# Third LayerNorm on GpSimd inside the second attention, token sums on GpSimd, and a later rounding sum in a 4-bit feed-forward

## The edit

The third LayerNorm's fold, power, normalisation and modulation go to GpSimd for batches 0 to 5, inside the loop over the second attention's residual adds. For batches 6 and 7 GpSimd folds and takes the power after the last add, and VectorE normalises and modulates in the feed-forward's second step. `h` is now modulated along the free axis with two further broadcasts, so TensorE and ScalarE do 16 more small products and four more copies ahead of the weights, and the two transposes of each pair, ScalarE's normalisation and its modulation are gone. The tokens' first subtraction goes from VectorE to GpSimd. The activations' subtraction moves to the next step, and with it GpSimd's part, the transposes, the down projection and the add move one step on. The scale's lower bound comes from a memset tile, in `scalar_tensor_tensor` in place of `tensor_scalar`. ScalarE's order within a step changes.

```diff
@@ -315,7 +315,7 @@
 
         def pe_ln_transpose(pe, s, L):
             pe.wait_ge(s_id, 2)
-            pe.wait_ge(mod[L]["bc_read"], 2)
+            pe.wait_ge(mod[L]["bc_read"], 6)
             pe.sem_inc(s["xn_free"], 2)
             with pe.Fori(0, NB // 4) as i:
                 for c in range(4):
@@ -1662,23 +1662,83 @@
                 xs = x[:, b * TPB:(b + 1) * TPB, :]
                 pool.tensor_tensor(xs, xs, b_y[b % 2].rearrange("p (t e) -> p t e", t=TPB), op=ALU.add)\
                     .then_inc(m["added"], 1)
+                if 0 <= b - 1 < LN3_TURNS - 1:
+                    ln3_fold(pool, b - 1, TPB)
+                    pool_ln3_root(pool, b - 1, TPB)
+                    pool_ln3_normalise(pool, b - 1)
+                    ln3_modulate(pool, b - 1)
...
+        LN3_TURNS = NB - 1
+        LN3_FOLD = 8
+
+        def ln3_fold(eng, turn, tiles_):
+
+            f, n = ffn, LN3_FOLD * turn
+            ts = slice(TPB * turn, TPB * turn + tiles_)
+            eng.wait_ge(ln[3]["stat"], ln[3]["stat0"] + TPB * turn + tiles_)
+            mean_e, var_e, mean_o, var_o = (stats[:, ts, i] for i in (1, 2, 4, 5))
+            mean2, mean, diff, varsum, sq, quarter, var = (lnt[:, i, ts] for i in range(7))
+            eng.tensor_tensor(mean2, mean_e, mean_o, op=ALU.add).then_inc(f["fold"], 1)
+            eng.tensor_tensor(diff, mean_e, mean_o, op=ALU.subtract).then_inc(f["fold"], 1)
+            eng.tensor_tensor(varsum, var_e, var_o, op=ALU.add).then_inc(f["fold"], 1)
+            eng.wait_ge(f["fold"], n + 3)
+            eng.tensor_scalar(mean, mean2, 0.5, None, ALU.mult).then_inc(f["fold"], 1)
+            eng.tensor_tensor(sq, diff, diff, op=ALU.mult).then_inc(f["fold"], 1)
+            eng.tensor_scalar(varsum, varsum, 1.0 / P, EPS, ALU.mult, ALU.add).then_inc(f["fold"], 1)
+            eng.wait_ge(f["fold"], n + 6)
+            eng.tensor_scalar(quarter, sq, 0.25, None, ALU.mult).then_inc(f["fold"], 1)
+            eng.wait_ge(f["fold"], n + 7)
+            eng.tensor_tensor(var, varsum, quarter, op=ALU.add).then_inc(f["fold"], 1)
+
+        def pool_ln3_root(pool, turn, tiles_):
+            ts = slice(TPB * turn, TPB * turn + tiles_)
+            pool.wait_ge(ffn["fold"], LN3_FOLD * (turn + 1))
+            pool.tensor_tensor(lnt[:, 7, ts], lnt[:, 6, ts], half[:, ts], op=ALU.pow).then_inc(ffn["root"], 1)
+
+        def pool_ln3_normalise(pool, b):
+            pool.wait_ge(ffn["root"], b + 1)
+            for t in range(TPB * b, TPB * b + TPB):
+                pool.tensor_scalar(h[:, t, :], x[:, t, :], lnt[:, 1, t:t + 1], lnt[:, 7, t:t + 1],
+                                   ALU.subtract, ALU.mult).then_inc(ffn["xhat"], 1)
+
...
+        def ln3_modulate(eng, b, nb=1):
+            f = ffn
+            hb = h[:, TPB * b:TPB * (b + nb), :].rearrange("p (b t) e -> p b t e", t=TPB)
+            spread = lambda kind: bc[:, b:b + nb, kind, :].unsqueeze(2).to_broadcast([P, nb, TPB, P])
+            eng.wait_ge(f["xhat"], TPB * (b + nb))
+            eng.tensor_tensor(hb, hb, spread(2), op=ALU.mult).then_inc(f["scaled"], nb)
+            eng.wait_ge(f["scaled"], b + nb)
+            eng.tensor_tensor(hb, hb, spread(1), op=ALU.add).then_inc(f["h"], nb)
+
+        def dve_ln3_tail(dve):
+            dve_ln3_normalise(dve, NB - 2)
+            dve_ln3_normalise(dve, NB - 1)
+            ln3_modulate(dve, NB - 2, 2)
+
...
+        def h_pair(t):
+            return h[:, 2 * t:2 * t + 2, :].rearrange("p t e -> p (t e)")
...
             def q_T(t):
                 pe.wait_ge(f["hq"], t + 1)
-                pe.wait_ge(f["hT"], min(t + 3, NPAIR))
-                if t:
-                    pe.wait_ge(f["qT"], f["qT0"] + t)
+                if t >= 2:
+                    pe.wait_ge(f["qT"], f["qT0"] + t - 1)
                 for n in range(2):
-                    mm = pe.transpose(F_QT[:, n * P:(n + 1) * P], hq[t % 2][:, n * P:(n + 1) * P], ident[:])
+                    mm = pe.transpose(F_QT[t % 2][:, n * P:(n + 1) * P], hq[t % 2][:, n * P:(n + 1) * P], ident[:])
                 mm.then_inc(f["qT_mm"], 1)
 
...
-            x_T(0)
-            h_back(0)
-            for s in range(NPAIR + 4):
-                if s + 1 < NPAIR:
-                    x_T(s + 1)
-                if 0 <= s - 1 < NPAIR:
+            for s in range(1, NPAIR + 4):
+                if s - 1 < NPAIR:
                     q_T(s - 1)
                     gate_up(s - 1)
-                if s + 1 < NPAIR:
-                    h_back(s + 1)
-                if 0 <= s - 3 < NPAIR:
-                    a_T(s - 3)
-                    down(s - 3)
+                if 0 <= s - 4 < NPAIR:
+                    a_T(s - 4)
+                    down(s - 4)
 
...
-            act.wait_ge(f["ready"], 2)
-            normal(0)
-            normal(1)
-            modulate(0)
+            act.wait_ge(f["base"], 1)
             for s in range(NPAIR + 4):
-                if s + 1 < NPAIR:
-                    modulate(s + 1)
-                if s + 2 < NPAIR:
-                    normal(s + 2)
                 if 0 <= s - 1 < NPAIR:
                     q_T(s - 1)
                 if s < NPAIR:
                     h_magic_(s)
+                if 0 <= s - 1 < NPAIR:
+                    silu(s - 1)
+                if 0 <= s - 4 < NPAIR:
+                    a_T(s - 4)
                 if 0 <= s - 2 < NPAIR:
                     a_magic(s - 2)
-                if 0 <= s - 1 < NPAIR:
-                    silu(s - 1)
-                if 0 <= s - 3 < NPAIR:
-                    a_T(s - 3)
 
         AB, HB = slice(0, PW // QB), slice(PW // QB, NBK)
 
@@ -1959,20 +1974,26 @@
                 xt = x[:, 2 * t:2 * t + 2, :]
                 dve.tensor_tensor(xt, F_Y, xt, ALU.add).then_inc(f["added"], 1)
 
-            dve.wait_ge(ln[3]["root"], ln[3]["root0"] + 1)
-            dve.scalar_tensor_tensor(nmr, lnt[:, 1, :], -1.0, lnt[:, 7, :], ALU.mult, ALU.mult).then_inc(f["ready"], 1)
-            for s in range(NPAIR + 4):
-                h, a, q = s, s - 2, s % 4
-                with_h, with_a = h < NPAIR, 0 <= a < NPAIR
-                n = (1 if with_h else 0) + (1 if with_a else 0)
-                if n:
+            def a_sum(t):
+                dve.wait_ge(f["a_magic"], t + 1)
+                if t >= 2:
+                    dve.wait_ge(f["aq"], t - 1)
+                dve.tensor_tensor(f_sum[t % 2], f_magic[t % 2], f_norm[t % 2], ALU.subtract).then_inc(f["a_sum"], 1)
+
+            dve.wait_ge(f["base"], 2)
+            for s in range(NPAIR + 5):
+                h_, a, q = s, s - 2, s % 4
+                with_h, with_a = h_ < NPAIR, 0 <= a < NPAIR
+                if with_h or with_a:
                     cols = slice(0 if with_a else PW // QB, NBK if with_h else PW // QB)
                     if with_h:
-                        dve.wait_ge(f["h_mm"], h + 1)
+                        dve.wait_ge(f["h"], h_ + 1)
                         if s >= 4:
                             dve.wait_ge(f["hq"], s - 3)
-                        dve.tensor_reduce(f_max[q][:, HB], blocks_of(F_H), AX_X, ALU.max, apply_absolute_value=True)\
+                        dve.tensor_reduce(f_max[q][:, HB], blocks_of(h_pair(h_)), AX_X, ALU.max, apply_absolute_value=True)\
                            .then_inc(f["max"], 1)
+                    if 0 <= s - 3 < NPAIR:
+                        a_sum(s - 3)
                     if with_a:
                         dve.wait_ge(f["silu"], f["silu0"] + a + 1)
                         if a >= 2:
@@ -1986,38 +2007,34 @@
                                           apply_absolute_value=True).then_inc(f["max"], 1)
                     done = min(s + 1, NPAIR) + max(0, min(s - 1, NPAIR))
                     dve.wait_ge(f["max"], done)
-                    dve.tensor_scalar(f_scale[q][:, cols], f_max[q][:, cols], 1.0 / 6.0, 1e-12, ALU.mult, ALU.max)\
+                    least = f_floor.to_broadcast([P, cols.stop - cols.start])
+                    dve.scalar_tensor_tensor(f_scale[q][:, cols], f_max[q][:, cols], 1.0 / 6.0, least, ALU.mult, ALU.max)\
                        .then_inc(f["inv"], 1)
                     dve.wait_ge(f["inv"], 2 * s + 1)
                     dve.reciprocal(f_inv[q][:, cols], f_scale[q][:, cols]).then_inc(f["inv"], 1)
                     dve.wait_ge(f["inv"], 2 * s + 2)
                     if with_h:
-                        dve.scalar_tensor_tensor(blocks_of(h_norm[h % 3]), blocks_of(F_H), SHRINK, widen(f_inv[q][:, HB]),
-                                                 ALU.mult, ALU.mult).then_inc(f["h_norm"], 1)
+                        if h_ >= 3:
+                            dve.wait_ge(f["hq"], h_ - 2)
+                        dve.scalar_tensor_tensor(blocks_of(h_norm[h_ % 3]), blocks_of(h_pair(h_)), SHRINK,
+                                                 widen(f_inv[q][:, HB]), ALU.mult, ALU.mult).then_inc(f["h_norm"], 1)
                     if with_a:
-                        if a >= 2:
```

(78 more changed lines are left out.)

## The program it belongs to

```python
def fp4_quant_dequant(x):                      # BLOCK = 16
    xb = x.reshape(shape[:-1] + (shape[-1] // BLOCK, BLOCK))
    scale = jnp.max(jnp.abs(xb), axis=-1, keepdims=True) / 6.0
    scale = jnp.maximum(scale, jnp.float32(1e-12))
    xn = xb / scale
    idx = jnp.searchsorted(_MID, jnp.abs(xn))
    return (_GRID[idx] * jnp.sign(xn) * scale).reshape(shape)

def _L1_ffn_ref(x, w_gate, w_up, w_down):      # 128 -> 352 -> 128
    gate, y = fp4_linear(x, w_gate), fp4_linear(x, w_up)
    return fp4_linear(jax.nn.silu(gate) * y, w_down)

h = _layernorm(x) * (1 + ca) + sa
x = x + ga * _L1_attn_ref(h, ...)              # block-sparse attention, the "second attention"
h = _layernorm(x) * (1 + cb) + sb              # the "third LayerNorm", counted from zero
x = x + gb * _L1_ffn_ref(h, ...)
```

## Baseline

| | before |
|---|---|
| median of 3 runs | 498.19 us |
| profiled execution: its own time | 493.57 us |
| profiled execution: span | 491.5 us |
| TensorE busy, mean granted clock | 391.3 us (80%), 0.904 of full speed |
| VectorE busy | 297.2 us (60%) |
| ScalarE busy | 223.5 us (45%) |
| GpSimd busy | 163.2 us (33%) |
| second attention's last residual add ends | about 400.6 us |
| first block maximum of the feed-forward | 408.6 us |
| end of the span | 491.5 us |

### Its profile

The page is one execution under the profiler, slowest core; times in us unless marked ns, Lnnn a source line. Parts: engine busy times, 40 slices in busy tenths (PEclk is TensorE's granted clock), DMA queues, the critical chain, the costliest instruction groups (busy, mean ns, idle before and its releaser), DMA issues.

```text
span 491.5 us, 10897 instructions
## 1 busy us (share of the span) xinstructions
PE 391.3 (80%) x4184; PEld 248.6 (51%) x4184; DVE 297.2 (60%) x680; ACT 223.5 (45%) x455; POOL 163.2 (33%) x227
## 2 busy tenths in 40 slices
PE   3787999999999998889899973366899825667756
PEld 2454555555555554655566653134666623345535
DVE  7564576776667325368745566543577732778770
ACT  4413566566565653351133343233455316576540
POOL 4620000054235427027347773200010142355532
PEclk9997799999999999799989998567899975899985
DMA  5422310111122195001223202000000000000000
GB/s 155 59 34 43 46 51 2 52 51 40 36 59 65 32 305 143 0 12 48 70 65 92 62 2 85 0 0 3 3 4 4 4 2 0 0 11 12 21 22 22
DMA packets 21689, 21.14 MB, mean 43 GB/s; under 512 B 2983, under 2 KB 16043, under 8 KB 21640
## 3 DMA queue, kind: packets, MB, share of 16 engines
q1 hardware_dynamic: 20136, 18.35, 14.9%
q0 software_dynamic: 1504, 2.12, 1.3%
HBM read 12.80 MB, written 6.27 MB: 39 GB/s over the span
## 4 chain that ended last, share of the span: by engine, by line
PE 57%; DVE 19%; ACT 9%; issue 7%; DMA 3%; POOL 3%; SPq 1%; DVEq 1%; ACTq 0%; POOLq 0%
PE ps L754 13%; PE ps L803 7%; PE ps L745 5%; PE ps L1301 4%; PE ps L1164 3%; PE ps L1466 3%; PE ps L1316 2%; DVE arena L1216 2%; DVE arena L1989 2%; PE ps L1175 1%; DVE arena L1985 1%; PE ps L1480 1%; DVE arena L1980 1%; DMA arena<-arena 1%; ACT arena L1921 1%
## 5 line engine op out<-in xcount | busy, mean ns | idle before, releaser
L901 DVE TENSOR_REDUCE arena<-ps 128x2 f32<-128x512 f32 x128 | 82.6, 687 | 47.6 <-PE ps L745 47.5
L970 ACT ACTIVATE arena<-ps 128x512 f32<-128x512 f32 x128 | 69.6, 594 | 50.5 <-PE ps L754 50.5
L745 PE MATMUL ps<-arena 32*128 32x256 f32 x512 | 86.4, 415 | 3.5 <-DVE arena L901 1.8
L754 PE MATMUL ps<-arena 32*128 32x256 f32 x512 | 81.8, 414 | 0.9 <-ACT arena L737 0.9
L754 PEld LDWEIGHTS ps<-arena 32*128 32x128 f32 x512 | 53.5, 192 | 26.9 <-issue 19.2
L745 PEld LDWEIGHTS ps<-arena 32*128 32x128 f32 x512 | 55.2, 191 | 8.3 <-DVE arena L901 3.3
L803 PE MATMUL ps<-arena 128*9 128x256 f32 (+1 forms) x512 | 40.3, 388 | 0.0
L1129 POOL DMA_INDIRECT routed<-arena x31 | 32.9, 1062 | 22.2 <-DVE arena L1358 13.0
L1663 POOL TENSOR_TENSOR x<-x,arena 128x256 f32<-128x256 f32 x8 | 5.8, 727 | 82.0 <-DVE arena L1630 82.0
L1164 PE MATMUL ps<-hT,weights 128*128 128x512 f32 x64 | 31.6, 626 | 0.0
L1837 PE MATMUL ps<-wmod,arena 128*128 128x352 f32 x64 | 24.1, 526 | 4.4 <-ACT arena L1907 3.6
(11 more groups left out here) (283 smaller groups left out, 801.0 us busy)
## 6 DMA issues: line engine op xcount, KB each, us to landing
arena<-arena SPq DMA_DIRECT2D x34, 64.0 KB
slots<-zeros SPq DMA_DIRECT2D x8, 258.0 KB, 8.8
arena<-slots SPq DMA_DIRECT2D x16, 129.0 KB, 2.2
bc<-mod_rows SPq DMA_DIRECT2D x8, 256.0 KB, 3.0
weights<-in_wgu SPq DMA_DIRECT2D x8, 256.0 KB, 3.8
x<-in_x SPq DMA_DIRECT2D x4, 256.0 KB, 4.8
weights<-in_wdn SPq DMA_DIRECT2D x2, 512.0 KB, 8.1
arena<-routed SPq DMA_DIRECT2D x4, 256.0 KB, 3.7
```

The source lines that it names most:

```text
L745: return pe.matmul(NAT_BANK[(4 * group + j) % 3][:, qt * SEQ:(qt + 1) * SEQ], qp[32 * r_:32 * r_ + 32, b // 2, g, at + qt * P:at + (qt + 1 ...
L754: return pe.matmul(T_BANK[(4 * group + r_) % 3][:, kt * SEQ:(kt + 1) * SEQ], kp[32 * r_:32 * r_ + 32, b // 2, g, at + kt * P:at + (kt + 1) ...
L901: dve.tensor_reduce(by_head[:, :, NAT_ROWS[j], g2], NAT_BANK[fill % 3].rearrange("p (t k) -> p t k", t=TPB), AX_X, ALU.max).then_inc(s["na ...
L970: act.activation(prob[fill % 8], T_BANK[fill % 3], ACT.Exp, scale=SCALE).then_inc(s["exp"], 1)
```

## Forecast, written ahead of the run

The prediction took the handover to the feed-forward and its loop's chain of waits as bounds: 498.2 + 8 (handover) + 2.5 (loop) + 1.4 (end) = 510 us, range 500 to 519; chance of slower 0.58.

## Measured

The kernel now needs 5.8% more time.

The kernel with the change took 525.09 us (median of 4 runs, 523.26 to 528.3), against 498.07 us before (492.79 to 502.5). The ratio is 1.0583, with a 95% interval of 1.0517 to 1.0648: slower by about 27 us.

A forecast was written before the change was run, and what follows sets the result against it.

The forecast's parts named there:

- Handover: From the second attention's residual adds to the feed-forward's first block maximum: GpSimd's LayerNorm turns queue, start 8 us late.
- Start-up: From the first block maximum to the first product of SiLU and up: the prediction gave no term for it.
- Loop: Feed-forward's seven rounds: subtraction before the next product still waits for the magic; 54.6 against 52.8, with token's magic +2.5 us.
- End: After the feed-forward's last product: the add of pair 5 now follows the last subtraction, +1.4 us.
- Extra broadcasts in idle time: Extra modulation broadcasts ahead of the feed-forward: they fall into TensorE's idle time, no time added.
- The opposite case: Feed-forward loop: subtraction's round trip and contended scale leave it, rounds 6.8 us, 7 us back, about 501; not slower: 0.06 plus 0.36.

## Afterwards

### Why the prediction was right in direction and wrong in size

The main cause of the measured 27 us is the activations' rounding subtraction (the sum), delayed by a step: on VectorE it was put before the product of SiLU and up, on ScalarE the square and magic that it needs were put behind SiLU and copies, and the two orders closed a circle of waits of 9.7 us a pair where a pair had taken 7.8. Seven rounds grew from 52.8 to 65.5 us, and the extra step left one more pair to run alone at the end, 5.9 us. With the sum, ScalarE's order and the steps behind them put back the kernel took 506.1 us instead of 525.1, and with the sum only moved behind the add of the same step 505.9 us, its rounds then 46.6 us. The second cause is the LayerNorm on GpSimd, 8 us.

- **Handover, forecast 8 us late: right.** The prediction took six turns of 6.0 us from the first attention and let them queue behind each other. The first block maximum came 8.05 us later, counted from the first add; a turn lasted 5.95 us. With GpSimd doing four batches instead of six, the start came 10 us earlier and the kernel took 514.4 us.
- **Start-up, forecast without a change: 1.2 us too little.** The first gate/up took 5.06 us against 4.00 before. TensorE had been idle for 20.2 us ahead of its first transposes of the feed-forward, against 7.2; with GpSimd doing four batches it was 10.4 us, and that gate/up still took 5.06.
- **Loop, forecast +2.5 us: the step that failed.** The forecast's circle went through gate/up, SiLU, copies, magic, sum and product, 8.05 us (its terms as listed add to 7.95), 7.15 in the two rounds without copies, which gave +1.8 us, with 0.7 on top. Measured was +12.7 us, 9.36 us a round. Three things were missing. First, the transposes don't only follow gate/up; they also wait for the residual add of the pair before, which ends VectorE's step 4.22 us after the product, so TensorE waited 0.73 us more. Second, the sum was counted at 0.95 us, but took 1.3 us on average and up to 2.04 us where it began beside GpSimd's scaling. That VectorE and GpSimd hold each other up was visible before, where a scale of 60 columns took 1.03 us beside GpSimd and 0.20 us without. The Trainium skill says in "SBUF — State Buffer", section "Who interferes with whom", that a VectorE instruction with two inputs in SBUF contends with a GpSimd instruction that reads SBUF; this trace agrees, with 2.04 us beside GpSimd and 0.89 us alone. Third, gate/up was counted at 2.7 us, but took 5.0 us at the 1.2 GHz level in two rounds and over 4 in two more.

  Round by round: the first took 7.16 us, as forecast, though its chain ran through the token's magic. The second and third have no add to wait for, so the forecast path was the one that ran, and took 9.70 and 10.29 us; gate/up's 5.0 instead of 2.7 us, 2.3 us more in each, accounts for about all of the 2.5 and 2.2 us that they lay over the forecast. The other four took 9.3 to 9.7 us, 6.2 us over the forecast together: two of them with gate/up at 2.6, by the wait for the add and the longer sum; in the last two gate/up ended 0.9 and 0.5 us after that add.
- **End, forecast +1.4 us: mis-sized, +5.9 measured.** The prediction saw that pair 5's add falls behind the last sum, which it did. It priced that below a whole turn, but after the last product's scaling VectorE now adds pair 4, not pair 5, and each pair's transposes wait for the add of the pair before: three turns of 6.0 us remain and not two.
- **Extra broadcasts in idle time: right.** From the last copy of the experts' results to the first add of the second attention it took 71.3 us, and 71.4 before.
- **The opposite case, rounds of TensorE's serial 6.8 us:** it describes the kernel with the sum behind the add, whose last four rounds took 6.5 to 6.7 us. The later sum as an idea was sound there, its place in the change wasn't; but the extra pair at the end took back what the rounds gained: 505.9 us in all, against 506.1 with the sum in its own step.

TensorE's lower clock alone didn't make the rounds long: its mean in them was 0.79 and 0.97 before, but two rounds with gate/up at 2.60 us took 9.7 us too. In the second and third round it did count, by an estimate of 4.6 us from the gate/up times above, and there it counted because the circle was closed. The third pair's gate/up took 4.30 us before the change and 5.03 with the square and magic put back ahead of the SiLU, and the rounds in which it ran took 7.8 and 6.9 us instead of 9.7. With the sum behind the add the clock was still 0.89, yet seven rounds took only 46.6 us, 6 us less than before. Why gate/up fell to the lower level in just these rounds was not tested. How much the wait for the add and the collision are worth each was not measured: moving the sum took both away at once. With the sum left ahead of the product, but the magic put back ahead of the SiLU, the rounds took 52.0 us and the kernel 510.4, so the circle needed both orders.

### What to carry to other kernels

When an operation is delayed by a step so that its input has time to come, look up where its producer stands in its own engine's order and what it now stands in front of: here the producer was delayed as well, and the consumer was put ahead of the loop's critical operation. Putting it at the end of the same step gave 19 us. Before idle time of an engine is filled, compare the work of one turn with the interval at which turns arrive, and ask what the following turn delivers: 6.6 us of GpSimd work a batch, where eight adds had come in 39.85 us, 5.7 apart on average, pushed the residual adds, and with them the next stage, back by 8 us. And an extra pipeline step is paid for at the end, here with a whole turn of 6.0 us.

### What the runs showed of the hardware that was not expected

- Giving the scale a second tile as input, in place of a constant, didn't free it from GpSimd: 0.22 us with GpSimd idle (60 columns), 1.26 us with it busy (44 columns), nearly as long as the form it replaced (1.36 us beside GpSimd, 44 columns).
- The collision goes both ways: where VectorE's sum began 0.01 us ahead of GpSimd's subtraction, the sum took 0.88 us and the subtraction 1.36 instead of 0.64.
- The same gate/up matmuls took 5.06, 2.60 and 5.01 us in three successive pairs of one execution. What sets the level from pair to pair wasn't tested.
